# The first four tiles of a fused expert layer: products ordered by kind, and the angles moved behind x

**Profile.** The page is one execution under the profiler, slowest core; times in us unless marked ns, Lnnn a source line. Parts: engine busy times, 40 slices in busy tenths (PEclk is TensorE's granted clock), DMA queues, the critical chain, the costliest instruction groups (busy, mean ns, idle before and its releaser), DMA issues.

```text
span 691.5 us, 12577 instructions
## 1 busy us (share of the span) xinstructions
PE 682.9 (99%) x4037; PEld 605.3 (88%) x4037; DVE 581.0 (84%) x973; ACT 463.9 (67%) x752; POOL 78.1 (11%) x132
## 2 busy tenths in 40 slices
PE   9999999999999999999999999999999999999996
PEld 5899888998898988989889988889989899899884
DVE  6977598897998879988798888988889888888767
ACT  6765867658676577666776577675677666776661
POOL 0020003200032000320002200112001210013003
PEclk9999999999999999999999999999999999999999
DMA  6855244744448344393434935448453483336701
GB/s 210 271 153 162 92 152 141 196 152 132 149 161 200 120 150 152 136 243 105 142 132 155 239 106 162 135 152 203 136 164 109 166 209 111 107 113 201 190 17 61
DMA packets 40457, 105.24 MB, mean 152 GB/s; under 512 B 4466, under 2 KB 6642, under 8 KB 40434
## 3 DMA queue, kind: packets, MB, share of 16 engines
q1 hardware_dynamic: 35394, 96.03, 42.0%
q0 software_dynamic: 4608, 8.39, 7.4%
q10 hardware_dynamic: 432, 0.53, 0.3%
HBM read 96.54 MB, written 8.39 MB: 152 GB/s over the span
## 4 chain that ended last, share of the span: by engine, by line
PE 94%; DVE 2%; ACT 1%; issue 1%; DMA 0%; SPq 0%; POOLq 0%; DVEq 0%; POOL 0%; ACTq 0%
PE row_bank L331 16%; PE row_bank L332 16%; PE row_bank L333 16%; PE h_bank L352 13%; PE h_bank L354 12%; PE h_bank L353 12%; PE h_bank L331 2%; PE h_bank L333 2%; PE h_bank L332 2%; DVE w_low L739 1%; ACT w_high L529 1%; DMA w_raw<-weights_dram 0%; DVE rows L809 0%; PE h_bank L423 0%; DVE x_low L732 0%
## 5 line engine op out<-in xcount | busy, mean ns | idle before, releaser
L331 PE MATMUL row_bank<-w_high,h_high 128*128 128x512 f32 x504 | 197.3, 391 | 0.0
L332 PE MATMUL row_bank<-w_low,h_high 128*128 128x512 f32 x504 | 197.2, 391 | 0.0
L333 PE MATMUL row_bank<-w_high,h_low 128*128 128x512 f32 x504 | 196.2, 389 | 0.0
L739 DVE TENSOR_TENSOR w_low<-w_raw,w_high 128x1024 fp32r<-128x1024 f32 x122 | 135.0, 1107 | 30.2 <-ACT w_high L529 29.6
L529 ACT CAST w_high<-w_raw 128x1024 fp32r<-128x1024 f32 x122 | 116.5, 956 | 17.8 <-PE row_bank L333 17.8
L536 ACT ACTIVATE hidden<-h_bank,bias 128x512 f32<-128x512 f32 x128 | 87.6, 684 | 41.1 <-DVE h_bank L795 23.8
L333 PEld LDWEIGHTS row_bank<-w_high,h_low 128*128 128x128 f32 x504 | 94.7, 188 | 20.6
L745 DVE TENSOR_TENSOR h_low<-hidden,h_high 128x512 fp32r<-128x512 f32 x126 | 87.0, 691 | 28.3 <-ACT h_high L542 27.7
L331 PEld LDWEIGHTS row_bank<-w_high,h_high 128*128 128x128 f32 x504 | 94.9, 188 | 16.6
L332 PEld LDWEIGHTS row_bank<-w_low,h_high 128*128 128x128 f32 x504 | 94.9, 188 | 15.8
L352 PE MATMUL h_bank<-t_high,s_high 128*128 128x256 f32 x318 | 90.5, 285 | 0.0
(11 more groups left out here) (126 smaller groups left out, 1207.9 us busy)
## 6 DMA issues: line engine op xcount, KB each, us to landing
w_raw<-weights_dram SPq DMA_DIRECT2D x124, 512.0 KB, 3.3
x_residual<-x_rows_dram SPq DMA_DIRECT2D x32, 256.0 KB, 3.5
x_residual<-params_dram POOLq DMA_DIRECT2D x32, 256.0 KB, 7.8
out_dram<-result SPq DMA_DIRECT2D x32, 256.0 KB, 3.9
x_raw<-xT_dram SPq DMA_DIRECT2D x30, 256.0 KB, 4.0
param<-params_dram SPq DMA_DIRECT2D x8, 512.0 KB, 5.4
w_raw<-weights_dram SPq DMA_DIRECT2D x7, 256.0 KB, 5.7
x_raw<-xT_dram ACTq DMA_DIRECT2D x2, 256.0 KB, 3.8
```

The costliest lines, as they stand in the source:

```text
L331: pe.matmul(bank, s_high, m_high, start=first, stop=False)
L332: pe.matmul(bank, s_high, m_low, start=False, stop=False)
L333: return pe.matmul(bank, s_low, m_high, start=False, stop=last)
L739: dve.tensor_tensor(low[:, part], w_raw[:, t % RING, part], as_f32(high[:, part]), ALU.subtract).then_inc(w_split, 1)
```

**Timings so far.**

- median of three runs: 694.59 us
- profiled execution: 693.23 us, span 691.5 us
- TensorE busy: 682.9 us (99%)
- VectorE busy: 581.0 us (84%)
- ScalarE busy: 463.9 us (67%)
- chain that ended last: TensorE 94%, VectorE 2%, ScalarE 1%

**Reference program.**

```python
# x (8, 512, 512); per sequence an expert e = itok[b]; E=8, H=512, I=2048
h = gelu(x[b] @ Wi[e] + bi[e])              # (512, 2048), exact GELU
o = h @ Wo[e] + bo[e]
r = o + x[b]
y = layernorm(r) * gamma[e] + beta[e]
# then each group of four columns is rotated, two by theta[b], two by phi[b]
out = stack([y0*ct + y1*st, -y0*st + y1*ct, y2*cp + y3*sp, -y2*sp + y3*cp])
```

**Change tried.** The first group takes three chunks, not two, over all four tiles, and inside a chunk goes by kind of product: high x high of all tiles, then high weights by low x, then low weights by high x. The last chunk goes tile by tile. The low weights of chunk 0 are made in one instruction over four tiles instead of 128 and 384 columns apart. On ScalarE's DMA queue x chunk 0 is issued ahead of the angles and x chunk 1 behind them. VectorE's reduction of the angles is split: three steps before the low part of x chunk 0, the rest behind it. ScalarE's two sines move behind the rounding of x chunk 1. Warm-up products go from 11 to 9.

```diff
-WARM_UPS = 11
+WARM_UPS = 9
...
-                pe.wait_ge(wi_split, 1)
-                pe.matmul(h_bank[:, 0, :], w_low[:, 0, cols], x_high[:, 0, :], start=False, stop=False)
-
-                for k in range(KC // 2):
+                for k in range(KC - 1):
                     cols = slice(k * P, (k + 1) * P)
                     tiles = range(0 if k else 1, RING)
-                    pe.wait_ge(x_split, k + 1)
+                    pe.wait_ge(x_high_ready, k + 1)
                     pe.wait_ge(wi_high_ready, k + 2)
                     for t in tiles:
-                        for moving in (x_high, x_low):
-                            pe.matmul(h_bank[:, t, :], w_high[:, t, cols], moving[:, k, :],
-                                      start=k == 0 and moving is x_high, stop=False)
-                    pe.wait_ge(wi_split, k + 2)
+                        pe.matmul(h_bank[:, t, :], w_high[:, t, cols], x_high[:, k, :], start=k == 0, stop=False)
+                    pe.wait_ge(x_split, k + 1)
                     for t in tiles:
+                        pe.matmul(h_bank[:, t, :], w_high[:, t, cols], x_low[:, k, :], start=False, stop=False)
+                    pe.wait_ge(wi_split, k + 1)
+                    for t in range(RING):
                         pe.matmul(h_bank[:, t, :], w_low[:, t, cols], x_high[:, k, :], start=False, stop=False)
...
-                k = KC // 2
-                pe.wait_ge(x_split, k + 1)
-                pe.wait_ge(wi_split, k + 2)
-                for t in range(LAG):
-                    chunk(t, k)
-                pe.wait_ge(x_split, KC)
-                pe.wait_ge(wi_split, KC + 1)
-                for t in range(LAG):
-                    chunk(t, KC - 1).then_inc(hidden_summed, 1)
-                for t in range(LAG, RING):
-                    chunk(t, k)
-                    chunk(t, KC - 1).then_inc(hidden_summed, 1)
+                k = KC - 1
+                cols = slice(k * P, (k + 1) * P)
+                pe.wait_ge(x_split, KC)
+                pe.wait_ge(wi_split, KC)
+                for t in range(RING):
+                    three_products(h_bank[:, t, :], (w_high[:, t, cols], w_low[:, t, cols]),
+                                   (x_high[:, k, :], x_low[:, k, :]), False, True).then_inc(hidden_summed, 1)
...
+            act.dma_start(x_raw[:, 0, :], xT[0][:, 0, :]).then_inc(x_landed[0], 16)
             act.dma_start(angle[:], angles.to_broadcast([P, BATCHES * 2])).then_inc(angle_landed, 16)
-            for k in range(KC // 2):
-                act.dma_start(x_raw[:, k, :], xT[0][:, k, :]).then_inc(x_landed[k], 16)
+            act.dma_start(x_raw[:, 1, :], xT[0][:, 1, :]).then_inc(x_landed[1], 16)
...
             high_x(0, range(1))
-            sines()
             high_w_in(0, 0, 1, first_landed)
             high_w_in(0, 1, RING - 1)
             for k in range(1, KC):
                 high_x(0, range(k, k + 1))
+                if k == 1:
+                    sines()
                 high_w_in(k)
...
+            count_turns()
+            low_x(0, range(1))
             reduce_angles()
-            low_x(0, range(1))
-            low_w_in(0, 1, 0, 1)
-            low_w_in(0, 2, 1, RING - 1)
-            for k in range(1, KC):
-                low_x(0, range(k, k + 1))
+            for k in range(KC):
+                if k > 0:
+                    low_x(0, range(k, k + 1))
                 low_w_in(k, k + 2)
```

More of the change, by code:

```diff
@@ L849, in make_shift, with count_turns @@
                 op.then_inc(tables_ready, 1)
+            two_pi = 2 * np.pi
+            def count_turns():
+                dve.wait_ge(angle_landed, 16)
+                dve.tensor_scalar(turns[:], angle[:], float(1 / two_pi), None, ALU.mult).then_inc(trig_step, 1)
+                dve.wait_ge(trig_step, 1)
+                dve.tensor_copy(whole_turns[:], turns[:]).then_inc(trig_step, 1)
+                dve.wait_ge(trig_step, 2)
+                dve.tensor_copy(turns[:], whole_turns[:]).then_inc(trig_step, 1)
             def reduce_angles():
-                two_pi = 2 * np.pi
                 part1 = float(np.float32(np.round(two_pi * 2**8) / 2**8))
@@ L856, in reduce_angles @@
                 part3 = float(np.float32(two_pi - part1 - part2))
-                steps = 0
+                dve.wait_ge(trig_step, 3)
+                steps = 3
                 def in_turn(op):
@@ L864, in in_turn @@
                     dve.wait_ge(trig_step, steps)
[L866 to L869, removed]
                 former_part = angle[:]
```

**Predicted.** All work after the first group was taken as bounded by TensorE. The 0.3 us won were used up and some 0.5 us lost in all: 694.59 + 0.5 = 695.1 us, range 693.9 to 696.8 us.

**Outcome.** Change in run time: +0.12%.

The changed kernel took 694.57 us in the median of 22 runs against 694.26 us of the kernel before, also 22 runs: 0.31 us more. The ratio is 1.0012 with a 95% interval of 1.0007 to 1.0018, so the change is a little slower, by less than 0.2%. The ratio is larger than the medians say because the new kernel scatters: 14 of its runs took 694.27 to 694.78 us and 8 took 695.83 to 696.85 us, while all 22 of the kernel before took 693.63 to 694.81 us. The means are 695.08 and 694.26 us, 0.82 us apart; the 14 shorter runs alone average 694.44 us, 0.18 us above the kernel before, so the other 0.64 us are the eight long runs.

The account below looks back on a forecast made before the run.

Parts of the forecast that it names:

- the hole: TensorE's only idle stretch in the first group, 0.49 us at 13.82 us, waiting for the last chunk; claimed to be filled.
- the gain: First 46 products without a gap, ending at 17.75 us where output products started at 18.03 us: 0.3 us won.
- the wait for tile 1: TensorE wants tile 1's low part at 20.9 us, VectorE makes it at 20.5 to 21.25 us: 0.4 us wait.
- the shift: Some 0.5 us lost in all by tile 1, claimed to reach the kernel's end unchanged.
- the change moves neither that landing: Landing of the weights of tiles 1 to 3, rounded at 7.16 us, claimed unmoved, as was the total of 48 products.
- the way to slower: With nine warm-ups TensorE idles over a microsecond; some ten real products at 0.43 us would add 2 us: 697.1 us.

**Why the forecast of no change held, and what it had wrong.**

**The outcome and its main cause.** The change costs 0.31 us in the median and 0.82 us in the mean. What all its runs share, 0.18 us in the mean of the 14 shorter ones, comes from the order of the products: the first group starts sooner, but its first two hidden tiles close too late. In the trace TensorE could have gone on to the output products at 17.31 us, 0.72 us sooner than before. It waited 0.38 us for VectorE's low part of tile 0, lost 0.16 us on that tile's products and waited 0.26 us for the low part of tile 1, and so began tile 1's output products at 20.83 us against 20.75 us. Shown by experiment: with everything else of the change kept and only the last two chunks tile by tile again, the time fell from 693.45 to 692.95 us with eleven warm-ups and from 693.63 to 693.30 us with nine, by 0.66 and 0.61 us in the means, to 0.26 and 0.18 us below the kernel before, and no wait for a low part was left in either trace. The other 0.64 us of the mean are the eight runs of 695.83 us and more, whose cause stays open.

**Right: the hole is filled and the gain given back.** The forecast said that the hole of 0.49 us ahead of the last chunk would close, that tile 0 would then close only after three whole chunks, and that TensorE would wait for the low parts. It turned a gain of 0.3 us at the end of the first group into a loss of 0.5 us at tile 1, 0.8 us in all; the trace has 0.80 us between the same two points. It put the wait for tile 1 at 0.4 us; the wait measured 0.26 us, with 0.16 us of slower products ahead of it that the forecast did not have. It also said that the shift would reach the end undiminished. From the first copy into `fifth` at about 29 us to the last one takes 619.64 us in the kernel before and 619.47 to 619.71 us in eight of the ten other traces (620.34 and 620.48 us in the other two). On one chip an execution of the changed kernel was 1.32 us behind one of the variant with the last two chunks tile by tile at the first of these copies, and 1.42 us behind at the last.

**Wrong: "the change moves neither that landing".** The forecast let the weights land as before and so started 46 of the 48 products at 7.3 us. They started at 6.75 us. The gain at the end of the first group was therefore 0.72 us and not 0.3 us, and the loss in the trace 0.08 us at tile 1 and 0.23 us at 26.42 us instead of 0.5 us. With x chunk 0 ahead of the angles on ScalarE's queue, x was rounded at 4.07 us instead of 5.04 us, the first weights at 5.41 instead of 6.01 us, those of tiles 1 to 3 at 6.10 instead of 6.65 us. Putting only the angles first again put the last of these back to 6.54 us. Single landings scatter, but the first weights bear it out: in six traces with the changed queue and ScalarE's sines moved they began to be rounded at 5.41 to 5.68 us, in two with the angles first at 5.94 and 5.98 us (one of the six had tiles 1 to 3 at 6.54 us as well). The whole chain, tile 0's GELU included, ran 0.4 us ahead of the forecast (GELU 15.57 us against 16.0 us forecast). The Trainium skill, page DMA: Bandwidth & Descriptors, section Queues, rings and completion order, says that each DMA engine takes turns between the queues that have work for it and consumes each queue in order; the earlier x agrees with that, and why SyncE's weights also gained is not shown by a run here.

**Partly luck.** The 0.5 us of the forecast lie between the 0.18 us of the shorter runs and the 0.82 us of the mean because two things that it left out of its sum, the sooner data and the long runs, pull in opposite directions. That the time stayed within 0.2%, which the forecast held most likely, is no test of this sum, since 0.2% is 1.4 us here.

**Partly right: the way to slower.** The forecast named a late clock behind nine warm-ups as the strongest way to a slower kernel, at 2 us, because TensorE would stand idle for over a microsecond ahead of its first real product. In the trace of the changed kernel this idle time was only 0.49 us, since the data came sooner. The late clock did occur where it could be isolated. In the kernel before, nine warm-ups instead of eleven left 1.17 us of idle time, the next seven products came about every 0.43 us (1.2 GHz) and the mean rose by 0.76 us. In the changed kernel with the angles first again, nine warm-ups gave 5 of 11 runs at 696.25 us or more, and eleven gave none above 694.40 us, though on another chip and without a trace of a long run. For the changed kernel as it is, the share stays open. Its 8 of 22 runs at 695.83 us or more would fit this cause, but 11 more runs of it on another chip had none that far out, their mean excess (0.43 us) equalled that with eleven warm-ups (0.40 us), and the one long run caught in a trace (694.80 us) had a clock that rose in time (products 0.23 us apart) and waited 1.10 us for the weights of chunk 1, which came to be rounded at 9.56 us instead of 7.61 us.

Whether the changed queue makes that landing scatter is open too. With x chunk 0 first, chunk 1's weights began to be rounded at 7.61 to 9.56 us in seven traces; with the angles first, at 7.62 to 8.35 us in four.

The Trainium skill, page TensorE: Matmul & The Clock Gate, part 1, says of the cold products that "it's run-variable". The traces agree: two executions of the changed kernel with the same nine warm-ups show them busy for 4.02 and 3.59 us, the clock having risen before their end in the second.

**Where the expected gain went.** Sooner data and a filled hole were worth 0.72 us at the end of the first group. The order that filled the hole took 0.80 us back. The wait for tile 0 is the length of its chain: GELU, rounding and low part follow one another from 15.57 to 17.64 us, and VectorE stood idle for 0.41 us ahead of the low part. The wait for tile 1 comes from VectorE's queue: that tile was rounded by 19.19 us, but VectorE worked through output weights and sums of x until 20.09 us before it made the low part. Putting that low part ahead of the sums was not tried.

**What to carry to other kernels.**

A hole on the busiest engine is worth filling only if the order that fills it does not delay the first result that the next stage needs: follow that result through every engine's queue before counting the gain. Issuing what gates the first product ahead of a small transfer that nothing needs yet won half a microsecond here. It also needs the consumers of the small transfer moved: with x alone put first in the kernel before, ScalarE's sines at 6.26 us stood ahead of the first weights, and the first product came at 6.92 us instead of 6.46 us. Let warm-up products reach up to the first real product: in the kernel before, 1.17 us of idle time there cost 0.76 us in the mean. Look at the spread of the runs and not at the median alone.

**What the runs showed of the hardware that was not expected.**

- The same transfer scatters by about 2 us from execution to execution: with x ahead of the angles, chunk 1's weights began to be rounded at 7.61, 8.03, 8.19, 8.48, 8.57, 9.35 and 9.56 us in seven traces of variants on several chips.
- A wait costs TensorE more than its length: the product behind a wait for a low part is followed by the next after 0.33 to 0.34 us instead of 0.23 us (17.69 to 18.03 us and 20.83 to 21.16 us in the changed kernel).
- The column of the granted clock read 1.00 in the stretch from 6.54 to 9.20 us of the kernel before with nine warm-ups, in which the products stood 0.43 us apart. There the distance between products told the level, and the column did not.
- In the changed kernel with eleven warm-ups these were busy for 4.03 us, hardly longer than nine (4.02 us), because the last ones already ran at the higher clock: they cost nothing, since the first real product came at 5.87 us against 5.85 us.
